# Mixture-of-experts blocks of a two-layer model: rows gathered and results added per tile, by tokens found with one-hot products

## Chip, cores and metric

One core of a Trainium2 chip. The metric is the device time of one execution of the whole program, in microseconds (us).

## What is computed

A small language model tower over 2 x 1024 tokens (T = 2048) with rows of D = 192, float32: embedding, attention, block 0 of experts, a Mamba layer, attention, an MLP, block 1 of experts. The two expert blocks matter here. Block 0 sends each token to the one expert of 8 with the largest logit; block 1 to the two best of 4, weighted by a softmax of the two logits.

```python
# block 0
routes = jnp.argmax(probs, axis=-1);  prob_max = jnp.max(probs, axis=-1)
h = jax.nn.gelu(jnp.einsum('td,edf->etf', xt, W1) + b1[:, None, :], approximate=False)
y = jnp.einsum('etf,efd->etd', h, W2) + b2[:, None, :]
out = jnp.take_along_axis(y, routes[None, :, None], axis=0)[0] * prob_max[:, None]
# block 1
topv, topi = jax.lax.top_k(logits, TOPK);  gates = jax.nn.softmax(topv, axis=-1)
for e in range(NEXP):
    he = jax.nn.gelu(xm @ exp_w1[e] + exp_b1[e], approximate=False)
    moe_out = moe_out + comb[..., e:e + 1] * (he @ exp_w2[e] + exp_b2[e])
return x + moe_out
```

xt and xm are layer-normalized rows; the result is added to the rows before normalization (H here; in block 1 also to rows that were kept in DRAM as H_KEPT since before the second attention).

## The kernel before

The program is raw code for each engine: a list PHASES of stages, in which every engine runs its own function with explicit semaphores; between two stages an engine drains. H holds the 2048 rows in SBUF as 16 blocks of 128. There are NT = 15 tiles of R = 256 rows in block 0 and 19 in block 1, enough that each expert's rows can start at a tile boundary whatever the routing; slots that no token fills are padding.

An expert block goes in three parts.

**Routing.** `router_pe` computes the logits (32 products, L765), `router_dve` picks experts, and with two products (L768, L769) counts tokens; from this it works out for every token its slot (SLF, cast to SLOT at L840) and for every tile its expert (TE, `tile_experts`, L845). Then `router_pool` scatters the normalized rows XT from SBUF into the DRAM buffer XSORT, 128 rows for an indirect DMA on GpSimd (L869): 16 in block 0, 32 in block 1, where each token has two slots. XSORT was filled with zeros ahead (in `attn_sp`). Beside it the gates are turned (L772), multiplied with the biases b2 (L779), and the products are added to H (L863).

**Tiles.** `tile_steps` runs the first two tiles, a loop over pairs and the last three. GpSimd (`moe_pool`) loads 192 KB a tile from XSORT (L935), two tiles ahead, when the buffer is free (`tile_turned`). TensorE (`moe_pe`) in the body of tile j turns tile j + 2 (L955), computes the first layer of tile j + 1 (L967) and the second layer of tile j in two halves of 128 rows (L978). ScalarE does the GELU. SP (`moe_sp`) loads the weights of tile j + 2, chosen by its expert (L896). VectorE (`moe_dve`) copies each half from PSUM into YB (L1039), and SP stores 192 KB to the DRAM buffer YSORT (L924). TensorE's first turn waits until L863 is through.

**Combining.** `combine_pool` waits until all tiles are stored and gathers the rows of each token from YSORT (L1047), 16 or 32 indirect DMAs; `combine_dve` multiplies each by its gate and adds it to H (L1056). In block 0 it takes the statistics of the next normalization (L343) with it. In block 1 SP first loads the kept rows back and VectorE adds them (L1311, L1315), and `store_sp` stores H to the output in four parts (L1261).

```python
for n in range(TOPK[l] * NB):
    pool.indirect_dma_start(XSORT[l], bass.IndirectOffsetOnAxis(ap=SLOT[:, n:n + 1], axis=0), XT[:, n % NB, :], None)
pool.wait_ge(sem(f"scattered{l}"), 16 * TOPK[l] * NB)
```

Of the kernel before, what the change touches and what calls it, by code (L numbers as in the profile page):

```python
# [5 lines left out]
F32 = mybir.dt.float32  # L6
# [7 lines left out]
P = 128  # L14
# [24 lines left out]
for _n in ("bq0", "bk0", "ln1_g", "ln1_b", "bq1", "bk1", "ln2_g", "ln2_b"):  # L39
# [11 lines left out]
    "counted", "slots_ready", "tile_experts", "xt_evac", "tile_turned", "y_evac", "y_stored0", "y_stored1", "combined",  # L51
    "b2_added", "b2_weighted", "bo_added", "cxT_ready", "cx_turned", "k_taken", "max_whole", "exp_router", "gates", "gates_rows",
    "gates_turned", "kq_0", "kq_1", "kq_2", "kq_3", "ln_done", "ln_dve", "ln_root", "ln_scaled", "ln_turned",
# [21 lines left out]
def build(nc, A, out):  # L75
    ctx = ExitStack()
    with ctx:  # L77
# [39 lines left out]
        b2 = [sb(f"b2{l}", [E, D], F32) for l, E in enumerate((E0, E1))]  # L117
# [3 lines left out]
        iota = sb("iota", [P, max(NT)], F32)  # L121
# [70 lines left out]
        GT = at([P, NB, E0], F32)  # L192
# [16 lines left out]
        YGT = at([P, 2 * NB, D], F32)  # L209
# [3 lines left out]
        GTT = at([E0, T], F32)  # L213
# [21 lines left out]
        XSORT = [dram(f"xsort{l}", [NT[l] * R, D], F32) for l in range(2)]  # L235
        YSORT = [dram(f"ysort{l}", [NT[l] * R, D], F32) for l in range(2)]
# [3 lines left out]
        def barrier(eng, k):  # L240
# [10 lines left out]
                 (wr[0][:, :, :], A["wr0"]), (wr[1][:, :, :], A["wr1"]), (b2[0][:, :], A["b20"]), (b2[1][:, :], A["b21"]),  # L251
# [437 lines left out]
        def attn_sp(sp, l):  # L689
# [33 lines left out]
            if l == 0:  # L723
                sp.wait_ge(sem("zeros_set"), 1)
                for n in range(2):
                    sp.dma_start(XSORT[n].rearrange("(j p) d -> p j d", p=P), zrow[:, :].unsqueeze(1).broadcast_to([P, NT[n] * R // P, D]))\
                      .then_inc(sem("rows_zeroed"), 16)
# [32 lines left out]
        def router_pe(pe, l, n):  # L760
# [9 lines left out]
            pe.wait_ge(sem("gates"), 1)  # L770
            for b in range(NB):
                last = pe.transpose(PS[0:E, 1 + b // 4, b % 4 * P:(b % 4 + 1) * P], GT[:, b, 0:E], ident[:, :])  # L772
                if b % 4 == 3:
                    last.then_inc(sem("gates_turned"), 1)
            for b in range(NB):
                pe.wait_ge(sem("gates_rows"), b // 4 + 1)
                if b >= 3:
                    pe.wait_ge(sem("b2_added"), b - 2)
                pe.matmul(PS[:, 5 + b % 3, 0:D], GTT[0:E, b * P:(b + 1) * P], b2[l][:, :], start=True, stop=True)\  # L779
                  .then_inc(sem("b2_weighted"), 1)  # L780
# [689 lines left out]
```

## Time and profile before

| | us |
|---|---|
| median of 3 runs | 1587.99 (1584.09 to 1590.22) |
| the profiled execution, its time | 1586.31 |
| its span in the profile | 1584.4 |
| TensorE busy | 1274.6 (80% of the span) |
| VectorE busy | 798.7 (50%) |
| ScalarE busy | 690.0 (44%) |
| GpSimd busy | 281.4 (18%) |

How to read the profile: times count from the start of the span. PE is TensorE's products, PEld its weight loads, DVE VectorE, ACT ScalarE, POOL GpSimd, SP the engine that issues most DMAs; a q behind a name is the engine's queue of instructions that do no arithmetic. A float32 product stands as two instructions in the trace. "Arena" is the one large SBUF buffer in which most tiles lie. An issue of an indirect DMA on POOL is shown with the time in which GpSimd builds it; its landing comes later.

### The profile page before, as it was taken

The page shows a single profiled execution, that of the slowest core. Times are in us where ns is not written, and L with a number is a line of the kernel's source. Part 1 is how long each engine was busy: PE and PEld are TensorE (multiplying, and loading weights), DVE is VectorE, ACT ScalarE, POOL GpSimd, SP SyncE. Part 2 cuts the span into 40 slices and gives each one's busy share as a digit, 9 for nine tenths or more (in the row PEclk, how much of TensorE's full clock was granted, in tenths as well). Part 3 has the DMA queues.
Part 4 walks back from the last instruction along what each step waited for, and adds up shares of the span by engine and source line. Part 5 has one row for each costly group of instructions (what it writes and reads, how often), then busy time and mean ns, then how long its engine had stood idle before and what let it go on. Part 6 is the DMA issues. An engine that isn't in the chain of part 4 may idle for free. (4 is left out here: it accounts for less than half of the span.)

```text
span 1584.4 us, 23993 instructions
## 1 busy us (share of the span) xinstructions
PE 1274.6 (80%) x7712; PEld 738.7 (47%) x7712; DVE 798.7 (50%) x1746; ACT 690.0 (44%) x943; POOL 281.4 (18%) x470
## 2 busy tenths in 40 slices
PE   3859999999976999383495999999999961999960
PEld 2422333333375999331251333333355751899960
DVE  3857888888552000244775888888840141000012
ACT  3505666666722333044060666666663220444310
POOL 3530110000004000310071000110001016000026
PEclk9967999999975999787595999999999965999985
DMA  5130111111314565202022011111001013465533
GB/s 83 45 115 20 33 31 30 30 30 31 113 58 131 155 169 153 70 1 60 40 78 82 27 32 34 32 30 30 21 1 31 1 42 104 114 166 172 173 119 107
DMA packets 67756, 110.69 MB, mean 70 GB/s; under 512 B 19448, under 2 KB 41356, under 8 KB 67436
## 3 DMA queue, kind: packets, MB, share of 16 engines
q1 hardware_dynamic: 60220, 92.62, 19.9%
q0 software_dynamic: 7296, 16.66, 4.2%
q8 instruction: 36, 0.59, 0.2%
q10 hardware_dynamic: 176, 0.59, 0.1%
q14 instruction: 28, 0.23, 0.1%
HBM read 78.60 MB, written 30.93 MB: 69 GB/s over the span
## 5 line engine op out<-in xcount | busy, mean ns | idle before, releaser
L638 DVE TENSOR_REDUCE arena<-PS 128x1 f32<-128x512 f32 x768 | 491.0, 683 | 109.9 <-PE PS L504 106.9
L584 ACT ACTIVATE arena<-PS 128x1024 f32<-128x1024 f32 x384 | 391.2, 1023 | 184.9 <-PE PS L514 183.3
L504 PE MATMUL PS<-arena 96*128 96x512 bf16 x768 | 305.0, 406 | 67.8 <-DMA arena<-qparts 28.2
L514 PE MATMUL PS<-arena 99*128 99x512 bf16 x768 | 232.4, 386 | 3.4 <-ACT arena L584 1.5
L504 PEld LDWEIGHTS PS<-arena 96*128 96x128 bf16 x768 | 72.6, 98 | 297.8 <-DVE arena L638 204.2
L526 PE MATMUL PS<-arena 128*32 128x256 f32 x3072 | 206.7, 387 | 0.1
L1039 DVE COPY arena<-PS 128x192 f32<-128x192 f32 x68 | 24.3, 358 | 349.1 <-PE PS L978 349.1
L967 PE MATMUL PS<-arena 96*128 96x256 f32 x816 | 185.4, 383 | 0.2 <-ACT arena L1007 0.2
L967 PEld LDWEIGHTS PS<-arena 96*128 96x128 f32 x816 | 154.2, 192 | 21.9 <-issue 0.8
L978 PE MATMUL PS<-arena 128*128 128x192 f32 x816 | 137.9, 326 | 0.0
L978 PEld LDWEIGHTS PS<-arena 128*128 128x128 f32 x816 | 134.3, 190 | 1.7
L526 PEld LDWEIGHTS PS<-arena 128*32 128x32 f32 x3072 | 80.4, 109 | 116.2 <-ACT arena L584 56.4
L1017 ACT ACTIVATE arena<-PS,arena 128x256 f32<-128x256 f32 x204 | 96.3, 472 | 78.3 <-PE PS L967 78.2
L605 POOL TENSOR_TENSOR arena<-arena,ones 128x8 bf16<-128x8 f32 x48 | 9.7, 202 | 573.6 <-DVE arena L643 573.6
L514 PEld LDWEIGHTS PS<-arena 99*128 99x128 bf16 x768 | 70.4, 99 | 58.4 <-issue 13.6
L377 PE MATMUL PS<-ident,arena 128*96 128x128 f32 x160 | 29.5, 365 | 70.0 <-DVE arena L354 70.0
L869 POOL DMA_INDIRECT xsort<-arena x48 | 46.8, 975 | 173.6 <-DVE arena L840 159.6
L1047 POOL DMA_INDIRECT arena<-ysort,arena x48 | 49.3, 1028 | 99.7 <-DMA ysort<-arena 85.7
L935 POOL DMA_DIRECT2D arena<-xsort x34 | 24.4, 718 | 239.1 <-PE PS L955 224.6
L1007 ACT ACTIVATE arena<-PS,c 96x256 f32<-96x256 f32 x38 | 19.2, 556 | 105.8 <-PE PS L955 105.8
L377 PEld LDWEIGHTS PS<-ident,arena 128*96 128x96 f32 x160 | 25.7, 170 | 74.5 <-issue 42.6
L955 PE MATMUL PS<-ident,arena 128*96 128x128 f32 x136 | 22.1, 290 | 43.4 <-DMA arena<-xsort 43.4
(160 smaller groups left out, 1182.9 us busy)
## 6 DMA issues: line engine op xcount, KB each, us to landing
arena<-in_moe_w SPq DMA_DIRECT2D x68, 576.0 KB, 4.3
arena<-xsort POOLq DMA_DIRECT2D x34, 192.0 KB, 4.8
ysort<-arena SPq DMA_DIRECT2D x34, 192.0 KB, 4.1
kparts<-arena SPq DMA_DIRECT2D x24, 192.0 KB
qparts<-arena SPq DMA_DIRECT2D x24, 192.0 KB
arena<-kparts SPq DMA_DIRECT2D x48, 96.0 KB
arena<-qparts SPq DMA_DIRECT2D x48, 96.0 KB
xsort<-zrow SPq DMA_DIRECT2D x1, 3648.0 KB, 22.1
```

The lines of the kernel that those rows point to most:

```text
L377: last = pe.transpose(PS[0:DH, j, q * P:(q + 1) * P], XT[:, b, k * DH:(k + 1) * DH], ident[:, :])
L504: pe.matmul(PS[:, SQ_BANK[x % 2][half], :], KQ[1][s][0:KA, qb * P:(qb + 1) * P], KQ[0][s][0:KA, half * 512:(half + 1) * 512], start=True, ...
L514: last = pe.matmul(PS[:, 2 + 2 * (x % 2) + half, :], KQ[0][s][:, kb * P:(kb + 1) * P], KQ[1][s][:, half * 512:(half + 1) * 512], start=Tru ...
L526: last = pe.matmul(PS[VW * j:VW * (j + 1), 7, 0:S // 4], VS[:, s, kb, :], PR[:, x % 8, j * (S // 4):(j + 1) * (S // 4)], start=kb == 0, st ...
L584: act.activation(PR[:, x % 8, :].rearrange("p (a b) -> p a b", a=2), PS[:, 2 + 2 * (x % 2):4 + 2 * (x % 2), :], ACT.Exp).then_inc(sem("k_t ...
L638: v.tensor_reduce(MH[:, s, qb, half:half + 1], PS[:, SQ_BANK[x % 2][half], :], AX, ALU.max).then_inc(sem("max_part"), 1)
L869: pool.indirect_dma_start(XSORT[l], bass.IndirectOffsetOnAxis(ap=SLOT[:, n:n + 1], axis=0), XT[:, n % NB, :], None)\
L935: pool.dma_start(XIN[:, x % 2, :, :], src.rearrange("(r p) d -> p r d", p=P)).then_inc(sem(f"x_loaded{l}_{x % 2}"), 16)
L967: last = pe.matmul(PS[:, 2 + n % 4, 0:R], W1s[:, s, k, f * P:(f + 1) * P], XTT[:, s, k, :], start=k == 0, stop=k == 1)
L978: last = pe.matmul(PS[:, 6 + r, 0:D], HT[:, s, f, r * P:(r + 1) * P], W2s[:, s, f, :], start=f == 0, stop=f == FC - 1)
L1017: act.activation(HT[:, s, f, 0:R], PS[:, 2 + (6 * x + f) % 4, 0:R], ACT.Gelu, bias=B1s[:, s, f:f + 1])\
L1047: pool.indirect_dma_start(YGT[:, n, :], None, YSORT[l], bass.IndirectOffsetOnAxis(ap=SLOT[:, n:n + 1], axis=0))\
```

## The change

The slots are no longer used to move rows; the kernel finds the token (and gate) of every slot instead. Slot s is split into s >> 7 (its group of 128, column of a tile half) and s & 127 (its partition). For each of the 16 or 32 blocks of assignments, VectorE makes a one-hot row of the low part (OLO, 128 wide) and a right side RHS with two parts: the one-hot of the high part times (token - T - low part), and times the gate. TensorE sums these products over all blocks in one PSUM bank (16 products of 60 columns, 32 of 76). What comes out is, for each slot, its token and its gate; an empty slot gets the number of one of 128 zero rows behind the real ones.

SP stores XT once to XROWS and H once to HROWS (in block 1 after the kept rows are added, which moves to the routing). GpSimd gathers 128 rows at a time from XROWS by token, two for a tile, and after each half of the second layer adds the 128 results to HROWS with an indirect DMA that accumulates. As a token's rows may stand in several tiles in block 1, each adding DMA waits until the one before it has landed. VectorE adds the bias b2 of the tile's expert (loaded per tile by SP) and multiplies by the gate. XSORT, YSORT, their zeroing, the bias products and the combining stage go; block 0 loads H back from HROWS, block 1 copies HROWS to the output from DRAM to DRAM.

```diff
@@ router_pe
-            pe.wait_ge(sem("gates"), 1)
...
-                last = pe.transpose(PS[0:E, 1 + b // 4, b % 4 * P:(b % 4 + 1) * P], GT[:, b, 0:E], ident[:, :])
...
-                pe.matmul(PS[:, 5 + b % 3, 0:D], GTT[0:E, b * P:(b + 1) * P], b2[l][:, :], start=True, stop=True)\
+            KB, w = TOPK[l] * NB, 4 * NT[l]
+            for n in range(KB):
+                pe.wait_ge(sem("slot_onehot"), n + 1)
+                last = pe.matmul(PS[:, 7, 0:w], OLO[:, n, :], RHS[:, w * n:w * (n + 1)], start=n == 0, stop=n == KB - 1)
+            last.then_inc(sem("slots_placed"), 1)
@@ router_dve
-            v.tensor_copy(SLOT[:, 0:KB], SLF[:, 0:KB]).then_inc(sem("slots_ready"), 1)
+            c(v.tensor_copy(slot, SLF[:, 0:KB]))
+            c(v.tensor_scalar(hi, slot, 7, None, ALU.logical_shift_right))
+            c(v.tensor_scalar(lo, slot, P - 1, None, ALU.bitwise_and))
+            c(v.tensor_copy(hif, hi))
+            c(v.tensor_copy(lof, lo))
+            c(v.tensor_tensor(val, tokc[:, 0:KB], lof, ALU.subtract))
+            c(v.tensor_tensor(eq, iota[:, 0:w].unsqueeze(1).broadcast_to([P, KB, w]), deep(hif), ALU.is_equal))
+            c(v.tensor_tensor(rhs[:, :, 0], eq, deep(val), ALU.mult))
...
+            c(v.tensor_tensor(rhs[:, :, 1], eq, deep(GK[:, :, :].rearrange("p k b -> p (k b)")[:, 0:KB]), ALU.mult))
+            for n in range(KB):
+                v.tensor_scalar(OLO[:, n, :], iota[:, :], LOF[:, n:n + 1], None, ALU.is_equal).then_inc(sem("slot_onehot"), 1)
...
+            v.wait_ge(sem("slots_placed"), 1)
+            v.tensor_scalar(TOK[:, 0:w], PS[:, 7, 0:w], tokc[:, 2 * NB:2 * NB + 1], None, ALU.add).then_inc(sem("tokens_ready"), 1)
+            v.tensor_copy(GSL[:, 0:w], PS[:, 7, w:2 * w]).then_inc(sem("gates_placed"), 1)
+            if l == 1:
+                v.wait_ge(sem("h_back"), 16)
+                v.tensor_tensor(H[:, :, :], H[:, :, :], HK[:, :, :], ALU.add).then_inc(sem("h_whole"), 1)
@@ router_sp
+            sp.wait_ge(sem("ln_scaled"), NB)
+            sp.dma_start(by_block(XROWS[l]), XT[:, :, :]).then_inc(sem("rows_stored"), 16)
+            if l == 0:
+                sp.dma_start(by_block(HROWS[l]), H[:, :, :]).then_inc(sem("h_stored"), 16)
@@ moe_sp
+            def last_bias(e, s):
+                sp.dma_start(B2s[:, s, :], W[3][bass.ds(e, 1)].broadcast_to([P, D])).then_inc(sem(f"mlp_v{s}"), 16)
...
-                sp.wait_ge(sem("y_evac"), 4 * i + 2 * (x + 1))
...
-                sp.dma_start(dst.rearrange("(r p) d -> p r d", p=P), YB[:, x % 2, :, :]).then_inc(sem(f"y_stored{x % 2}"), 16)
+                    sp.wait_ge(sem("y_biased"), 4 * i + 2 * (x + 1))
+                    last_bias(e, x % 2)
@@ moe_pool
+            def gather(j):
+                for r in range(2):
+                    c = 2 * j + r
+                    pool.indirect_dma_start(XIN[:, j % 2, r, :], None, XROWS[l], bass.IndirectOffsetOnAxis(ap=TOK[:, c:c + 1], axis=0))\
+                        .then_inc(sem(f"x_loaded{l}_{j % 2}"), 16)
+
+            def add_rows(j, r):
+                c = 2 * j + r
+                pool.wait_ge(sem("y_evac"), c + 1)
+                if c:
+                    before = (c - 1) // 2
+                    pool.wait_ge(sem(f"y_added{l}_{before % 2}"), 32 * (before // 2) + 16 * ((c - 1) % 2 + 1))
+                pool.indirect_dma_start(HROWS[l], bass.IndirectOffsetOnAxis(ap=TOK[:, c:c + 1], axis=0), YB[:, j % 2, r, :], None,
+                                        compute_op=ALU.add).then_inc(sem(f"y_added{l}_{j % 2}"), 16)
...
+            gather(0)
+            gather(1)
+            pool.wait_ge(sem("tile_turned"), 1)
+            gather(2)
+            pool.wait_ge(sem("h_stored"), 16)
+            for j in range(NT[l]):
+                if j + 3 < NT[l]:
+                    pool.wait_ge(sem("tile_turned"), j + 2)
+                    gather(j + 3)
+                add_rows(j, 0)
+                add_rows(j, 1)
@@ moe_dve
-                    v.tensor_copy(YB[:, s, r, :], PS[:, 6 + r, 0:D]).then_inc(sem("y_evac"), 1)
+                    v.tensor_tensor(YB[:, s, r, :], PS[:, 6 + r, 0:D], B2s[:, s, :], ALU.add).then_inc(sem("y_biased"), 1)
+                    v.wait_ge(sem("y_biased"), 4 * i + c + 1)
+                    v.tensor_scalar(YB[:, s, r, :], YB[:, s, r, :], gate(i, c), None, ALU.mult).then_inc(sem("y_evac"), 1)
@@ combining and store
+        def combine_sp(sp):
+            rows_added(sp, 0)
+            for g in range(NG):
+                sp.dma_start(H[:, 4 * g:4 * g + 4, :], by_block(HROWS[0])[:, 4 * g:4 * g + 4, :]).then_inc(sem("h_loaded"), 16)
...
+            rows_added(sp, 1)
...
-                sp.dma_start(out[g * G:(g + 1) * G].rearrange("(b p) d -> p b d", p=P), H[:, 4 * g:4 * g + 4, :]).then_inc(sem("stored"), 16)
+                sp.dma_start(out[g * G:(g + 1) * G], HROWS[1][g * G:(g + 1) * G]).then_inc(sem("stored"), 16)
```

Two places in the order of instructions. First GpSimd's queue in block 1, before, with what each row waits for (x31 is a count; from L877 to L877 is the loop over pairs of tiles):

```order
L869 DMA xsort<-arena 4864x192 [waits cleared,phase_left,rows_zeroed,slots_ready]
L869 DMA xsort<-arena 4864x192 x31
L935 DMA arena<-xsort 128x2x192 [waits scattered1]
L935 DMA arena<-xsort 128x2x192
L935 DMA arena<-xsort 128x2x192 [waits tile_turned] x2
```

and in the change (L948 gathers, L957 adds):

```order
L948 DMA arena<-xrows,arena 128x192 [waits cleared,phase_left,tokens_ready,rows_stored,rows_zeroed]
L948 DMA arena<-xrows,arena 128x192 x3
L948 DMA arena<-xrows,arena 128x192 [waits tile_turned]
L948 DMA arena<-xrows,arena 128x192
L948 DMA arena<-xrows,arena 128x192 [waits tile_turned,h_stored]
L948 DMA arena<-xrows,arena 128x192
L957 DMA hrows<-arena 2176x192 [waits y_evac]
L957 DMA hrows<-arena 2176x192 [waits y_added1_0,y_evac]
L948 DMA arena<-xrows,arena 128x192 [waits tile_turned]
L948 DMA arena<-xrows,arena 128x192
```

The 32 scatters ahead of the first load are gone, four gathers stand ahead of the tiles, and from then on adding DMAs, each behind the landing of the one before, stand between the gathers of later tiles in one queue.

Second, TensorE in block 1 between the counting products and the first turn, before:

```order
L769 MATMUL PS<-arena,ones 128x128
L772 MATMUL PS<-ident,arena 4x128 [waits gates]
L772 MATMUL PS<-ident,arena 4x128 x15
L779 MATMUL PS<-b,arena 128x192 [waits gates_rows] x3
L779 MATMUL PS<-b,arena 128x192 [waits b2_added,gates_rows] x13
L955 MATMUL PS<-ident,arena 96x128 [waits x_loaded1_0,b2_added,gates_rows]
```

and in the change:

```order
L776 MATMUL PS<-arena,ones 128x128
L780 MATMUL PS<-arena 128x76 [waits slot_onehot] x32
L983 MATMUL PS<-ident,arena 96x128 [waits x_loaded1_0,gates_placed]
```

Two groups of 16 that ran beside the scatters went, and 32 products came on which the first gather depends.

## Rows read from the trace of the kernel before

**Rows 1.** The page: busy time by engine.

```profile
PE 1274.6 (80%) x7712; PEld 738.7 (47%) x7712; DVE 798.7 (50%) x1746; ACT 690.0 (44%) x943; POOL 281.4 (18%) x470
```

**Rows 2.** The chain of waits, block 1: start us, us, what.

```profile
1299.03 1.06 POOL xsort L869
...
1338.67 2.33 DMA xsort<-arena
1341.02 2.67 POOLq L1278
...
1532.52 1.99 DMA ysort<-arena
1534.78 1.01 POOL arena L1047
...
1577.23 2.68 DMA arena<-ysort,arena
```

**Rows 3.** Timeline, block 0's head: start us, us, engine, line, [idle before].

```profile
476.70 0.18 DVE L840 CAST arena<-arena 128x16 int32<-128x16 f32 x1
...
504.56 0.66 PEld L955 LDWEIGHTS PS<-ident,arena 128*96 128x96 f32 x4 [0.31 <-DMA arena<-xsort]
```

**Rows 4.** Timeline, VectorE in block 1's routing.

```profile
1294.77 0.29 DVE L827 COPY arena<-PS 128x128 f32<-128x128 f32 x1 [1.37 <-PE PS L769]
...
1298.56 0.18 DVE L840 CAST arena<-arena 128x32 int32<-128x32 f32 x1
```

**Rows 5.** Timeline, TensorE at the start of block 1's tiles.

```profile
1348.20 0.66 PEld L955 LDWEIGHTS PS<-ident,arena 128*96 128x96 f32 x4 [0.34 <-DMA arena<-xsort]
```

**Rows 6.** Timeline, one pass of block 0's tile loop.

```profile
521.06 0.60 PE L955 MATMUL PS<-ident,arena 128*96 128x128 f32 x4
...
528.85 0.36 DVE L1039 COPY arena<-PS 128x192 f32<-128x192 f32 x1 [7.23 <-PE PS L978]
...
530.60 0.60 PE L955 MATMUL PS<-ident,arena 128*96 128x128 f32 x4
```

**Rows 7.** Timeline, end of block 1.

```profile
1526.36 0.36 DVE L1039 COPY arena<-PS 128x192 f32<-128x192 f32 x1 [6.86 <-PE PS L978]
...
1539.47 3.36 DVE L1315 TENSOR_TENSOR H<-H,arena 128x3072 f32<-128x3072 f32 x1 [6.98 <-DMA arena<-h_kept]
1539.88 3.77 POOL L1047 DMA_INDIRECT arena<-ysort,arena  x1 [0.30 <-issue]
```

**Rows 8.** Timeline, VectorE's 16 scalings in block 0's normalization.

```profile
450.51 4.72 DVE L354 TENSOR_SCALAR arena<-H,arena 128x192 f32<-128x192 f32 x16
```

**Rows 9.** Windows: bounds, length, busy us by engine (instructions), PEclk, DMA share, GB/s.

```profile
482.00:492.60 10.60, 10.54 (x33) 10.04 (x32) 5.38 (x16) 0.59 (x1) 7.86 (x10) 0.50 0.77 262
1282.00:1284.00 2.00, 2.00 (x20) 2.00 (x19) 0.00 (x0) 1.47 (x2) 0.00 (x0) 1.00 0.00 0
1286.00:1290.00 4.00, 4.00 (x20) 4.00 (x19) 0.00 (x0) 0.00 (x0) 0.00 (x0) 0.50 0.01 4
```

**Rows 10.** The gathers at L1047, from issue to landing.

```profile
DMA to landing us min/median/max: 2.5/2.6/5.5
```

**Rows 11.** The scatters at L869, from issue to landing.

```profile
DMA to landing us min/median/max: 2.3/2.3/8.1
```

**Rows 12.** DMA issues: engine, count, KB each, median us to landing.

```profile
ysort<-arena SPq DMA_DIRECT2D x34, 192.0 KB, 4.1
...
arena<-h_kept SPq DMA_DIRECT2D x1, 1536.0 KB, 6.3
```

**Rows 13.** Timeline, VectorE at the end of block 0.

```profile
642.98 0.36 DVE L1039 COPY arena<-PS 128x192 f32<-128x192 f32 x1 [6.86 <-PE PS L978]
...
644.87 0.36 DVE L1039 COPY arena<-PS 128x192 f32<-128x192 f32 x1 [1.52 <-PE PS L978]
...
675.11 0.61 DVE L343 BATCH_NORM_STATS2 arena<-H 128x6 f32<-128x192 f32 x2
```

**Rows 14.** The loads at L935, from issue to landing.

```profile
DMA to landing us min/median/max: 2.8/4.8/7.1
```

More of the change, by code:

```diff
@@ L191, in build @@
         SELF = at([P, P], F32)
-        GT = at([P, NB, E0], F32)
+        HIF = at([P, 2 * NB], F32)
+        LOF = at([P, 2 * NB], F32)
+        HII = at([P, 2 * NB], I32)
+        LOI = at([P, 2 * NB], I32)
+        VAL = at([P, 2 * NB], F32)
+        EQ = at([P, 2 * NB * 2 * max(NT)], F32)
+        RHS = at([P, 2 * NB * 4 * max(NT)], F32)
+        OLO = at([P, 2 * NB, P], F32)
+        TOK = at([P, 2 * max(NT)], I32)
+        GSL = at([P, 2 * max(NT)], F32)
+        B2s = at([P, 2, D], F32)
         GK = at([P, 2, NB], F32)
@@ L233, in build @@
         QK = [[dram(f"{n}parts{l}", [NH, 3, HD, S], BF16) for n in "kq"] for l in range(2)]
-        XSORT = [dram(f"xsort{l}", [NT[l] * R, D], F32) for l in range(2)]
-        YSORT = [dram(f"ysort{l}", [NT[l] * R, D], F32) for l in range(2)]
+        XROWS = [dram(f"xrows{l}", [T + P, D], F32) for l in range(2)]
+        HROWS = [dram(f"hrows{l}", [T + P, D], F32) for l in range(2)]
         block = ctx.enter_context(nc.Block())
@@ L1032, in moe_dve, with gate @@
         def moe_dve(v, l):
+            def gate(i, c):
+                return GSL[:, 4 * i + c:4 * i + c + 1] if isinstance(i, int) else GSL[:, bass.ds(4 * i + c, 1)]
             def body(i, x):
@@ L1050, in combine_dve @@
-        def combine_dve(v, l):
-            for n in range(TOPK[l] * NB):
-                k, b = n // NB, n % NB
-                v.wait_ge(sem(f"y_gathered{l}_{n // 4}"), 64)
-                if k:
-                    v.wait_ge(sem("combined"), b + 1)
-                v.scalar_tensor_tensor(H[:, b, :], YGT[:, n, :], GK[:, k, b:b + 1], H[:, b, :], ALU.mult, ALU.add).then_inc(sem("combined"), 1)
-                if l == 0 and b:
-                    v.wait_ge(sem("combined"), b)
-                    stats(v, b - 1)
-            if l == 0:
-                v.wait_ge(sem("combined"), NB)
-                stats(v, NB - 1)
+                    c = 2 * x + r
@@ L1065, in mlp_sp, with combine_dve @@
+        def combine_sp(sp):
+            rows_added(sp, 0)
+            for g in range(NG):
+                sp.dma_start(H[:, 4 * g:4 * g + 4, :], by_block(HROWS[0])[:, 4 * g:4 * g + 4, :]).then_inc(sem("h_loaded"), 16)
+        def combine_dve(v):
+            for b in range(NB):
+                v.wait_ge(sem("h_loaded"), 16 * NG)
+                stats(v, b)
         def mlp_sp(sp, W):
@@ L1351, in attention @@
             ]
-        moe1, combine1 = experts(1, "moe1", "ln2_g", "ln2_b")
         PHASES = [
```

144 lines of the change are left out of this document (51 added, 93 removed).

## The prediction

> **What bounds the kernel now.** I read the page first: TensorE is busy for 80% of the span and GpSimd for 18% [rows 1], so a gain must come from places where TensorE stands still, not from GpSimd's total. Then the chain of waits. In its last 285 us, which is block 1's experts, three stretches follow each other [rows 2]: 32 scatters on GpSimd, from 1299.03 to 1338.67 in 31 steps of 1.28, their landing (2.33), GpSimd's drain between phases (2.67) and the first load; the tile loop on TensorE; and 32 gathers on GpSimd from 1534.78 to 1577.23 with the last landing. Block 0 has the same with 16. The timeline gives the ends of these stretches. Block 0: the cast at L840 starts at 476.70, the second tile is turned at 504.56 [rows 3]. Block 1: 1298.56 and 1348.20 [rows 4, 5]. One pass of the loop takes 530.60 - 521.06 = 9.54 us [rows 6], and the page's rows for TensorE show no hole in it.
>
> **Head of each expert block: the scatters go, a chain on VectorE and TensorE comes.** Six small VectorE steps (L842 to L847 of the change) take a row's 0.18 plus 0.03 between two, 1.3 us. Three wide ones hold 480 elements a partition in block 0 and 1216 in block 1. The rows give 0.29 us for 128 elements [rows 4] and 3.36 for 3072 [rows 7], 1.04 ns an element: 0.69 and 1.45 us each with the gap. The gate steps between them add 0.6 and 0.7. So the first one-hot starts 4.0 us after 476.70, at 480.7, and 6.3 us after 1298.56, at 1304.9. One-hots on VectorE: 16 scalings of 192 elements took 4.72, so at most 0.30 each [rows 8]. TensorE sees two instructions for a float32 product. The router's 20 narrow instructions took 4.0 us at half clock, and 20 took 2.0 at full clock [rows 9]; weight loads limit both, and 60 or 76 moving columns are fewer than the 128 loaded. Its clock was at half at the end of the router's products, it then stands still but for four instructions, and it was at half in 482-492 too [rows 9], so I take 0.42 us for a product: 16 give 6.7, 32 give 13.4. VectorE is faster than that and falls out. With 0.3 to start, 0.5 for the copy to TOK and 0.3 for GpSimd's start, the first gather goes at 488.5 and at 1319.4.
>
> TensorE now turns two tiles after **four** gathers on GpSimd, in the scatters' steps of 1.28: the fourth goes 3.8 us later. In block 1 the change also puts the addition of the kept rows (3072 elements) on VectorE just then. That pair stands in the trace: the addition ran from 1539.47 for 3.36, and the GpSimd issue that began in it took 3.77 [rows 7] instead of about 1.0 [rows 2]. I add 2.8 us; if the two miss each other, block 1 is that much shorter.
>
> The landing of the fourth gather is 2.6 alone (median of L1047) [rows 10]; scatters issued while the first weights streamed took up to 8.1 [rows 11]. The weight loads wait for tile_experts, which now comes behind the one-hots, and two tiles' weights, 2.4 MB at the 262 GB/s of that stretch [rows 9], take 9 us, 487 to 496 in block 0; in block 1 the store of H (1.5 MB) does the same. I take 4.5, nearer to the median than to 8.1, since the load is past its peak. Second tile turned: 488.5 + 3.8 + 4.5 = 496.8 and 1319.4 + 3.8 + 2.8 + 4.5 = 1330.5. Gain 7.8 + 17.7 = **25.5 us**. Weights arrive before that. The products for b2 and their additions cost nothing now, as scatters cover them, and give nothing back. The stores of the rows to DRAM (SP, after ln_scaled) have the router's 64 narrow instructions and the whole chain above as cover; without it each would cost 6.3 us [rows 12]. SP's bias load waits for y_biased, with only the next tile's loads behind it.
>
> **The loop.** TensorE's work is unchanged. VectorE does two steps a half tile, 0.36 + 0.1 + 0.30 = 0.76 instead of 0.36; TensorE waits only for the first, so nothing. The new thing is GpSimd's queue: per tile two gathers and two adding DMAs, and each adding DMA waits for the landing of the one before. Call an adding DMA's issue to landing L and a gather's G. L stands in no row. Alone: not under a plain scatter, 2.3 [rows 11]; not over a gather and a scatter in series, 2.6 + 2.3 - 1.0 for one issue less = 3.9. I take the middle, 3.1, as reading and writing of different rows overlap. In the loop weights stream: the store of two half tiles took 4.1 at the median against 1.99 alone [rows 2, 12], so +2.1 for 192 KB and +1.0 for 96 KB: L = 4.1, G = 3.6; upper end L = 3.9 + 2.1 = 6.0.
>
> From a pass's start: copy at +7.79 [rows 6], first adding DMA at 8.8, second at 9.1 + L, behind it the next pair of gathers at 10.4 + L and 11.7 + L, landed at 11.7 + L + G. Their tile is turned at +19.08. So the loop holds its pace while L + G is up to 7.4 and 2(L + 0.3) up to 9.54, or L up to 4.5. With 7.7 the first misses by 0.3 in two passes: 0.15 x 30 passes = **5 us lost**.
>
> The Trainium skill (DMA: Bandwidth & Descriptors, "Anatomy of one DMA — SWDGE (gpsimd) path") puts a GpSimd DMA at 2.0 us plus its bytes over 436 GB/s, an estimate of 2.2 us for 96 KB. The gather's median of 2.6 is 0.4 above it [rows 10]. Taken for L, it would give the time of rival 1.
>
> **Tail of block 0.** The last two tiles have no loop work between them, and their copies start at 642.98 and follow every 1.9 us, less than L. Four adding DMAs in a chain: 643.9 + 3 x 3.4 + 3.1 = 657.2. Then H is loaded back: 6.3 for 1.5 MB [rows 12] and 0.7 for splitting it in four (an estimate, half of three further steps of SP's), 664.2; 16 statistics at 0.61 for two [rows 13], 5.0: 669.2. Now they end at 675.11 + 0.61 = 675.7. Gain **6.5 us**.
>
> **Tail of block 1.** The same chain from 1526.36 [rows 7]: 1527.3 + 13.3 = 1540.6. Then DRAM to DRAM, 1.5 MB in four DMAs: at least the 6.3 of a one-sided transfer, at most two in series, 12.6; I take 8.5, as both sides stream, with the issues in it. End 1549.2 against 1584.4: gain **35 us**.
>
> **Sum.** 25.5 + 6.5 + 35 - 5 = 62 us. The profiled execution took 1586.31 (span 1584.4), 1.7 below the median of 1587.99, less than the 6 us between the runs. Forecast: 1586.3 - 62 = **1524 us**. A measurement of this kernel can tell 0.5%, 8 us, from no change.
>
> **Rivals.**
> 1. *Adding is as cheap as copying.* L is the scatter's 2.3 alone [rows 11] and 3.3 in the loop. For it: 128 rows of 768 bytes, 8 per DMA engine. Against it: the destination must be read first. Loop loss 0 (gain 5), each tail 4 x 0.8 shorter: 1524 - 5 - 6 = 1513. Chance 0.12.
> 2. *GpSimd's chain of adding DMAs sets the pace moderately*, L = 5.0 in the loop: 2 x 5.3 = 10.6 a tile, 1.06 x 30 = 32 lost, tails 3 longer: 1586.3 - 67 + 32 + 3 = 1554. For it: loads under this traffic took 4.8 at the median [rows 14]. Chance 0.22.
> 3. *The same chain costs more than all gains.* L = 6.0: 12.6 a tile, 3.1 x 30 = 92 lost, tails 4 x 0.8 x 2 = 6 longer: 1586.3 - 67 + 92 + 6 = 1617, slower. It decides from L = 5.5 on, where 30 x 2.06 eats the 62. For it: 8.1 and 7.1 do occur [rows 11, 14]; against it: these are first transfers behind two tiles' weights at once. Chance 0.13.
> 4. *Tokens come late or the copy is slow, evening out.* No row comes near; 0.03 for no change.
> The forecast, L of 3.5 to 4.6, keeps 0.50 and its own range is 1515 to 1540; TensorE at full clock in the one-hot products would take up to 6 us off and lies in it.
>
> **How the numbers follow.** The likeliest case gives 1524. Down, rival 1 with the clock's 6 us and a late-gather margin reaches 1503. Up, rival 2 with L to 5.3 reaches 1580. Rival 3 is left out and a little at either end, 0.2 in all. Faster by over 0.5% (below 1580): 0.12 + 0.50 + 0.22 = 0.84; within: 0.03; slower: 0.13.
>
> **What would show it.** Scatters and final gathers gone; second tile turned 20 us after the cast in block 0 and 32 in block 1, TensorE's 16 and 32 products at 0.42 each at half clock. A pass of 9.5 to 9.8 us; adding DMAs landing 4.1 after issue in the loop, 3.1 at the end. GpSimd's first gather in block 1 near 3.8 us long. If a pass takes over 10 us with TensorE waiting for xrows or VectorE for the adding DMA, rivals 2 or 3 hold; if DRAM to DRAM takes over 13 us, the second tail is wrong.

## The result and the profile of the changed kernel

The changed kernel takes 1627.17 us (median of 4 runs, 1618.92 to 1635.47), the kernel before 1588.72 beside it. The ratio is 1.025, 95% interval [1.019, 1.031]: slower by some 2.5%, where the forecast was 1524 and the range ended at 1580. The profiled execution took 1628.89, its span 1627.0.

The page first: busy time by engine [rows 1], and the row of the adding DMAs (L957): busy time and mean, then the idle time before them and what ended most of it.

```profile
PE 1306.3 (80%) x7712; PEld 763.2 (47%) x7712; DVE 810.4 (50%) x1798; ACT 687.0 (42%) x935; POOL 339.6 (21%) x476
...
L957 POOL DMA_INDIRECT hrows<-arena x68 | 108.5, 1596 | 262.9 <-DMA hrows<-arena 189.6
```

Two things stand out. TensorE's busy time grew by 31.7 us for the same number of instructions, 7712; the windows below show a slower clock for it. And GpSimd stood 263 us before its adding DMAs, 190 of them until an earlier one had landed.

The waits: who waited for what, us in total, times, the longest. TensorE's turn of a tile (L983) stands 83.4 us for gathered rows, some 21 of them in the two heads and 62 in the loop.

```profile
PE PS L983 <- DMA arena<-xrows,arena: 83.4, 18, 11.1
```

I cut both kernels at the same events, the second tile's turn and the first copy of the last tile but one in each block, to see where the time went.

| stage | before | after | gain | forecast |
|---|---|---|---|---|
| head, block 0: cast of the slots to second turn | 27.9 | 22.6 | 5.2 | 7.8 |
| tiles, block 0: to the last tile but one | 138.4 | 179.6 | -41.1 | (both blocks) |
| tail, block 0: to the end of the statistics | 32.7 | 29.8 | 2.9 | 6.5 |
| head, block 1 | 49.6 | 32.6 | 17.0 | 17.7 |
| tiles, block 1 | 178.2 | 237.6 | -59.4 | -5 (both blocks) |
| tail, block 1: to the end of the span | 58.0 | 26.2 | 31.8 | 35 |

The gains outside the loop came to 57 of the 67 us forecast. The loop lost 100.5 instead of 5. The timeline of block 0's start [rows 3] and block 1's [rows 5]:

```profile
477.11 0.17 DVE L842 CAST arena<-arena 128x16 int32<-128x16 f32 x1
...
489.58 1.01 POOL L948 DMA_INDIRECT arena<-xrows,arena  x1 [71.42 <-DVE arena L870]
...
493.41 0.95 POOL L948 DMA_INDIRECT arena<-xrows,arena  x1 [0.30 <-issue]
...
499.73 0.66 PEld L983 LDWEIGHTS PS<-ident,arena 128*96 128x96 f32 x4 [0.25 <-DMA arena<-xrows,arena]
```

```profile
1337.29 13.94 PE L780 MATMUL PS<-arena 128*128 128x76 f32 x64 [10.56 <-DVE arena L863]
...
1351.54 3.35 DVE L874 TENSOR_TENSOR H<-H,arena 128x3072 f32<-128x3072 f32 x1
1352.36 3.46 POOL L948 DMA_INDIRECT arena<-xrows,arena  x1 [121.87 <-DVE arena L870]
...
1362.35 1.92 PE L983 MATMUL PS<-ident,arena 128*96 128x128 f32 x8 [11.12 <-DMA arena<-xrows,arena]
```

In both the gathers (L948) follow the products (L780) of the one-hot rows, and the turn (L983) follows the fourth gather's landing. Then the loop, GpSimd alone, with the idle time before each issue. L957 is the adding DMA, L948 the gather.

```profile
527.16 1.62 POOL L957 DMA_INDIRECT hrows<-arena  x1 [0.30 <-issue]
534.78 1.58 POOL L957 DMA_INDIRECT hrows<-arena  x1 [6.00 <-DMA hrows<-arena]
536.67 1.02 POOL L948 DMA_INDIRECT arena<-xrows,arena  x1 [0.30 <-issue]
```

The first half's DMA is issued at 527.16, the second's only at 534.78, after a step of 7.6. The gathers of a later tile, which stand behind both in the queue, come from 536.67 on. TensorE's turn at 542.62 then has waited 4.28 us for them. From issue to landing, all 68 adding DMAs of the changed kernel:

```profile
DMA to landing us min/median/max: 3.4/3.6/7.8
```

That row mixes two kinds. Taken apart, the 34 first halves land in 6.4 us at the median and the 34 second halves in 3.5. SP issues the second-layer weights (W2) of one tile at a time between 0.9 us after the first half's add and 2 us before it, and the first-layer weights (W1) of the next tile 1.6 to 2.4 us behind W2; the second half's add comes late in these loads or behind them. The chain of waits of block 1 shows the same as a closed ring, which repeats six times between 1432 and 1593:

```profile
1432.55 5.84 DMA hrows<-arena
...
1438.43 0.73 issue
1439.15 1.58 POOL hrows L957
...
1442.35 4.88 DMA arena<-xrows,arena
...
1447.36 1.08 PE PS L983 x4
1448.44 7.71 PE PS L995 x24
1456.15 1.97 PE PS L1006 x12
...
1459.24 6.28 DMA hrows<-arena
```

The first half's add lands (5.84), GpSimd wakes (0.73) and issues the second (1.58), then two gathers; the last lands (4.88), TensorE turns that tile, computes the first layer of another and half of a second layer (L1006 x12), and the next add in the ring starts, 26.7 us after the first. One round is two tiles, 19.08 in [rows 6] and 26.7 here. It has GpSimd's queue and a late gather in it, not the second add's landing.

Last, the windows of the two tile stretches (columns as in [rows 9]), of the changed kernel and then of the kernel before:

```profile
499.70:679.30 179.60, 153.49 (x743) 137.29 (x743) 17.73 (x53) 52.84 (x106) 67.64 (x52) 0.90 0.50 121
1363.20:1600.80 237.60, 201.48 (x951) 179.36 (x951) 23.44 (x68) 73.49 (x153) 88.19 (x68) 0.88 0.49 120
542.60:545.00 2.40, 2.38 (x8) 2.08 (x9) 0.00 (x0) 0.59 (x1) 0.00 (x0) 0.50 0.85 247
```

```profile
504.60:643.00 138.40, 138.40 (x743) 127.71 (x743) 9.32 (x27) 52.73 (x106) 9.24 (x13) 0.99 0.52 149
1348.20:1526.40 178.20, 178.00 (x951) 164.02 (x951) 12.21 (x35) 72.55 (x153) 12.10 (x17) 0.98 0.53 151
```

Of the 100.5 us lost, TensorE stood still for 62 (26.1 and 36.1, against 0.2 before) and was busy 38.6 longer (15.1 and 23.5) for the same instructions. The granted clock is 0.90 and 0.88, where it was 0.99 and 0.98. Right behind the wait of 4.28 at 542.62 it was 0.50, the lower of TensorE's two levels, 1.2 GHz. The ring above shows it too: 24 instructions of L995 take 7.71 us there, and 5.20 in the chain of the kernel before. So a long stall is paid twice. A short one need not be: after the wait of 1.53 at 528.61 the clock was 1.00 and the turn took 0.64, against 1.09 at 542.62.

### The profile page after: what moved, and what is told of

Same layout as the page of the kernel before. It is cut to its first block and busy times, and to the rows that moved or that the text cites. A ratio compares the mean times of both kernels' runs of the same rounds, so it can differ in the third digit from the quotient of the medians.

```text
span 1627.0 us, 24012 instructions
## 1 busy us (share of the span) xinstructions
PE 1306.3 (80%) x7712; PEld 763.2 (47%) x7712; DVE 810.4 (50%) x1798; ACT 687.0 (42%) x935; POOL 339.6 (21%) x476
## 5 line engine op out<-in xcount | busy, mean ns | idle before, releaser
L1070 DVE TENSOR_TENSOR arena<-PS,arena 128x192 f32<-128x192 f32 x68 | 24.4, 358 | 394.9 <-PE PS L1006 394.9
L995 PE MATMUL PS<-arena 96*128 96x256 f32 x816 | 216.9, 430 | 0.3 <-ACT arena L1034 0.3
L995 PEld LDWEIGHTS PS<-arena 96*128 96x128 f32 x816 | 177.6, 221 | 31.3 <-issue 1.0
L957 POOL DMA_INDIRECT hrows<-arena x68 | 108.5, 1596 | 262.9 <-DMA hrows<-arena 189.6
L1006 PE MATMUL PS<-arena 128*128 128x192 f32 x816 | 137.9, 326 | 0.0
L1006 PEld LDWEIGHTS PS<-arena 128*128 128x128 f32 x816 | 134.3, 190 | 1.8
L948 POOL DMA_INDIRECT arena<-xrows,arena x68 | 69.9, 1029 | 222.7 <-DVE arena L870 193.3
L983 PE MATMUL PS<-ident,arena 128*96 128x128 f32 x136 | 26.7, 334 | 83.4 <-DMA arena<-xrows,arena 83.4
L385 PE MATMUL PS<-ident,arena 128*96 128x128 f32 x160 | 31.0, 379 | 65.7 <-DVE arena L362 65.7
L1034 ACT ACTIVATE arena<-PS,c 96x256 f32<-96x256 f32 x38 | 19.2, 556 | 140.5 <-PE PS L983 140.5
L385 PEld LDWEIGHTS PS<-ident,arena 128*96 128x96 f32 x160 | 27.1, 177 | 70.3 <-issue 39.3
L983 PEld LDWEIGHTS PS<-ident,arena 128*96 128x96 f32 x136 | 17.8, 150 | 89.6 <-issue 70.8
```

Of the source, the lines that this page charges most:

```text
L385: last = pe.transpose(PS[0:DH, j, q * P:(q + 1) * P], XT[:, b, k * DH:(k + 1) * DH], ident[:, :])
L948: pool.indirect_dma_start(XIN[:, j % 2, r, :], None, XROWS[l], bass.IndirectOffsetOnAxis(ap=TOK[:, c:c + 1], axis=0))\
L957: pool.indirect_dma_start(HROWS[l], bass.IndirectOffsetOnAxis(ap=TOK[:, c:c + 1], axis=0), YB[:, j % 2, r, :], None, compute_op=ALU.add).t ...
L983: last = pe.transpose(PS[0:DH, s, k * R + r * P:k * R + (r + 1) * P], XIN[:, s, r, k * DH:(k + 1) * DH], ident[:, :])
L995: last = pe.matmul(PS[:, 2 + n % 4, 0:R], W1s[:, s, k, f * P:(f + 1) * P], XTT[:, s, k, :], start=k == 0, stop=k == 1)
L1006: last = pe.matmul(PS[:, 6 + r, 0:D], HT[:, s, f, r * P:(r + 1) * P], W2s[:, s, f, :], start=f == 0, stop=f == FC - 1)
```

## The experiments

After the result I held **theory A**: the weight streams beside the transfers stretch them, and since the second half's DMA waits for the first's, that goes straight into GpSimd's queue and makes the gathers behind it late. Its rivals stand in the expectations: among them that it is the adding as such, and, for the later runs, that the first add has its own reason to be long, or that any stream of weights does it. Diffs are against the changed kernel.

**e1, plain writes in place of the adds.** The output then lacks the sums: rows are overwritten.

```diff
-pool.indirect_dma_start(HROWS[l], ..., YB[:, j % 2, r, :], None, compute_op=ALU.add)
+pool.indirect_dma_start(HROWS[l], ..., YB[:, j % 2, r, :], None)
```

> Part left out: the indirect DMA of each half tile writes its 128 rows over HROWS instead of adding to them, so the output lacks the rows that were there; waits, queues and bytes written stay. In the changed kernel the first half's adding DMA takes 7.3 us from issue to landing in the loop and 4.0 with nothing beside it. Theory A (the wait for the landing, which stands in GpSimd's queue ahead of the next gathers, sets the pace; the weights streaming beside it make most of the 7.3): the plain write lands in about 5.5 to 6 in the loop and 2.3 to 2.6 alone, a tile gets some 1.5 us shorter, span about 1570 to 1585. Rival C (reading the old rows is what costs, beside the weights too): landing under 4.5 in the loop, the pace back at 9.5 to 9.8 us, span under 1545.

Measured: 1521.44 us in one run, span 1519.6. The time is where the rival that blames adding had it. The timeline of a tile's two writes, with the loads of W2 (573.95) and of the next tile's W1 (575.72), and then the landing of the write that was issued at 576.25:

```profile
573.11 1.00 POOL L957 DMA_INDIRECT hrows<-arena  x1 [1.74 <-DVE arena L1071]
573.95 0.33 SPq L910 DMA_DIRECT2D arena<-in_moe_w  x1
...
575.72 0.33 SPq L910 DMA_DIRECT2D arena<-in_moe_w  x1
...
576.25 0.98 POOL L957 DMA_INDIRECT hrows<-arena  x1 [2.14 <-DMA hrows<-arena]
...
582.65 1.00 POOL L957 DMA_INDIRECT hrows<-arena  x1 [2.86 <-DVE arena L1071]
```

```profile
DMA to landing us min/median/max: 5.6/5.6/5.6
```

The step from first to second half is 3.1 us where the add's was 7.6. But the weights don't spare a plain write. The second half's, issued with both loads under way, lands after 5.6 us, against 2.3 for one with nothing beside it: 3.3 more. So theory A's landing of 5.5 to 6 did come, in the other half. The first half's write, issued 0.8 before W2, has landed after 2.4, ahead of the stream, and 2.4 is the median of all first halves; that they would be caught too is what theory A had wrong. (Over all 68 the landing is 3.2 at the median, 2.3 to 6.3, which mixes the two cases.) The gathers now wait for the short landing only, and the two steps, 3.1 and 6.4, fit in a pass of 9.54. Nor is it the number of DMAs in the queue, which is unchanged.

**e2, adds without the weight stream.** Weights and biases are loaded for the first two tiles only and used for all tiles; the other loads of them are left out. (In e1 and e2 the values are wrong, so block 1 may route its tokens differently; the number and size of tiles and transfers stay.)

```diff
 def body(i, x):
-    if there(i, x + 2, l):
-        ...
+    pass
...
-pe.wait_ge(sem(f"mlp_w{s}"), 32 * i + 32 * (x // 2 + 1))
+pe.wait_ge(sem(f"mlp_w{s}"), 32)
...
-pe.wait_ge(sem(f"mlp_v{s}"), 32 * i + 32 * (x // 2 + 1))
+pe.wait_ge(sem(f"mlp_v{s}"), 32)
```

> Part left out: SP loads weights and biases for the first two tiles of each block only; all later tiles compute with these. Adding DMAs, gathers and their waits stay as in the changed kernel. Theory A: with no other traffic the adding DMA lands 4.0 us after issue in the loop as at the end of a block, L + G = 4.0 + 2.6 is under 7.4, TensorE no longer waits for gathers, a tile takes 9.5 us, span 1525 to 1535. Rival C (adding costs the 7 us by itself in the loop): landing stays at 6 to 7, span over 1580.

Measured: 1526.67 us in one run. All 68 adding DMAs of this run, from issue to landing, and one tile's pair:

```profile
DMA to landing us min/median/max: 3.5/3.6/3.8
```

```profile
570.59 1.63 POOL L948 DMA_INDIRECT hrows<-arena  x1 [1.21 <-DVE arena L1063]
574.96 1.58 POOL L948 DMA_INDIRECT hrows<-arena  x1 [2.75 <-DMA hrows<-arena]
```

They land in 3.5 to 3.8, every one (4.0 was expected), and the step is 4.4. So adding alone doesn't make 7.6 either: it takes **both**, an add and the weights beside it. In size the two costs come near a plain sum: an add alone lands in 3.6 and the weights put 3.3 on a write in e1, which makes 6.9. The step of 7.6 less the 0.75 for waking is 6.9 too, and the first halves' median is 6.4. What makes both necessary is the timing. Where W2 is issued 0.8 to 0.9 us behind the first half's transfer, e1's plain write lands in 2.4, before the stream reaches it; the change's add, 1.3 longer by itself, is still on its way and lands in 5.2 to 6.5. And it is the first half's landing that the next gathers wait for.

**e3, the gathers ahead in the queue.** The gathers of tile j + 4 now stand before the adds of tile j; there is a tile more of slack between a late add and TensorE.

```diff
+pool.wait_ge(sem("tile_turned"), 2)
+gather(3)
 for j in range(NT[l]):
-    if j + 3 < NT[l]:
-        pool.wait_ge(sem("tile_turned"), j + 2)
-        gather(j + 3)
+    if j + 4 < NT[l]:
+        pool.wait_ge(sem("tile_turned"), j + 3)
+        gather(j + 4)
```

> Only the order in GpSimd's queue changes: the gathers of tile j + 4 stand ahead of the adding DMAs of tile j instead of behind them. Theory A: TensorE's wait for xrows (101 us in all) goes, and the chain of adding DMAs is what is left, two landings and 0.6 us a tile, about 7.3 + 4.2 + 0.6 = 12.1 us or less if the landings get shorter away from the gathers; span 1560 to 1605 with VectorE now waiting for the adding DMA. Rival B (the DMA engines are simply too full for gathers, adding and weights together): gathers still late, span within 1% of 1627.

Measured: 1587.24 us (10 runs, 1579.69 to 1597.42), ratio to the kernel before 1.000 [0.997, 1.002]. That is 40 us off the change by order alone. The waits show what is left:

```profile
DVE arena L1072 <- DMA hrows<-arena: 140.5, 17, 11.2
...
PE PS L985 <- DMA arena<-xrows,arena: 48.0, 15, 11.4
```

TensorE's wait for rows fell from 83.4 to 48.0, and a new one came: VectorE, 140.5 us until an add has landed, as the result buffer of two tiles ago isn't free. The chain of waits in block 1 has lost TensorE altogether:

```profile
1418.48 5.18 DMA hrows<-arena
...
1428.90 5.32 DMA hrows<-arena
```

Add behind add, with a pair of gathers in every second gap, 10.4 us from one tile's first add to the next one's: the chain itself is the bound. So late gathers and the chain are two conditions, as the prediction had them, and both were broken; the first hid the second.

**e4, the two halves side by side.** The rows of a tile go to one expert, and a token has a slot with an expert once at most, so its two halves never hold the same token; only the padding rows coincide, and here each half has 128 of its own. The second half's add then needs no wait for the first's; a tile's first half waits for both of the tile before.

```diff
-XROWS = [dram(f"xrows{l}", [T + P, D], F32) for l in range(2)]
+XROWS = [dram(f"xrows{l}", [T + 2 * P, D], F32) for l in range(2)]
...
-if c:
-    before = (c - 1) // 2
-    pool.wait_ge(sem(f"y_added{l}_{before % 2}"), 32 * (before // 2) + 16 * ((c - 1) % 2 + 1))
+if j and r == 0:
+    pool.wait_ge(sem(f"y_added{l}_{(j - 1) % 2}"), 32 * ((j - 1) // 2) + 32)
```

> The two halves of a tile hold different tokens, so with separate padding rows for the second half (three small VectorE steps more, 0.6 us a block, and 128 more zero rows) the second adding DMA no longer waits for the first; the first waits for both of the tile before. GpSimd's order stays. Theory A: the second is issued 2 us after the first, the next gathers 4 to 5 us earlier than now, a tile takes 9.5 to 9.8 us, span 1525 to 1550. Rival B: the two landings overlap and each takes twice as long, over 9 us, span over 1600.

Measured: 1522.18 us (4 runs, 1520.47 to 1523.34), ratio 0.958 [0.956, 0.960], a little below what I had expected of it. A wait between two DMAs was worth 105 us. All its adding DMAs, then one tile's pair and the two tile stretches:

```profile
DMA to landing us min/median/max: 3.5/6.8/8.6
```

```profile
567.41 1.63 POOL L965 DMA_INDIRECT hrows<-arena  x1 [3.86 <-DVE arena L1080]
569.35 1.59 POOL L965 DMA_INDIRECT hrows<-arena  x1 [0.30 <-issue]
```

```profile
499.60:641.90 142.30, 141.04 (x743) 128.90 (x743) 17.88 (x52) 52.83 (x106) 67.52 (x52) 0.98 0.62 153
1318.10:1499.90 181.80, 179.91 (x951) 164.11 (x950) 23.35 (x68) 72.59 (x153) 88.14 (x68) 0.98 0.63 157
```

The adds are no faster, 6.8 us at the median; they are only no longer in series. The lengthening is by the weights and not by the two adds running at once: at the end of block 1, where no weights stream, the same overlapping pairs land in 3.5 to 3.6. The tile stretches are 142.3 and 181.8, within 4 us each of the kernel before, and the clock is back at 0.98.

**e5 and e6, the second-layer weights (W2) moved.** SP issues W2 of tile j + 2 after the first add of tile j has landed (e5), or after both (e6).

```diff
 sp.wait_ge(sem("mlp_down"), 4 * i + 2 * (x + 1))
+sp.wait_ge(sem(f"y_added{l}_{x % 2}"), 32 * i + 32 * (x // 2) + 16)
 second_layer(e, x % 2)
```

(e6 has `32 * i + 32 * (x // 2 + 1)` there.)

> SyncE issues the second-layer weights (W2) of tile j+2 only after the first of the two adding transfers of tile j has landed, where it issued them together with it; all else as in the change. Theory A (a read-and-add transfer is stretched by the W2 stream that starts in the same instant): the lengthening moves with the load. First-half adds land in 4.0 to 4.6 us (7.3 in the change), second-half adds, now beside the W2 stream, in 6 to 8; the sum of the two is as before or little less, so the time stays within 1.5% of the change, 1605 to 1635 us. Theory B (the first-half add is long for a reason of its own, being the first after an idle queue): first halves stay at 7 and second halves at 4. Theory C (any weight stream does it, the first-layer one of the next tile as well): both halves lie at 5.5 or more, and the time is above 1640.

> As the run before, but SyncE issues W2 of tile j+2 only after both adding transfers of tile j have landed. Theory A: both adds land in 4.0 to 4.6 us, the pair takes some 8.9 us with its issues, the gathers of tile j+3 are in POOL's queue 3 us earlier than in the change, and the time falls to 1530 to 1575 us; the first-layer load of the next tile, which stands behind W2 in SyncE's order, comes some 6 us later and has about 5 us of room. Theory C (any weight stream does it): the pushed-back first-layer load now meets the next tile's first add, which stays at 6 or more, and the time stays at 1600 or above. Rival D: the late weights become TensorE's wait (waits of the first-layer products on their weights over 50 us in sum, none to speak of in the change), and the time is above 1640.

Measured for e5: 1613.0 us in one run, in theory A's range. The timeline, with both engines' issues:

```profile
563.73 1.63 POOL L958 DMA_INDIRECT hrows<-arena  x1 [4.31 <-DMA hrows<-arena]
...
567.40 0.33 SPq L910 DMA_DIRECT2D arena<-in_moe_w  x1
...
568.15 1.58 POOL L958 DMA_INDIRECT hrows<-arena  x1 [2.79 <-DMA hrows<-arena]
...
576.79 1.63 POOL L958 DMA_INDIRECT hrows<-arena  x1 [4.44 <-DMA hrows<-arena]
```

The first half's step is now 4.4 (563.73 to 568.15), and W2 starts at 567.40, with W1 of the next tile behind it as always. The second half, issued beside them, holds back the next tile's add until 576.79, a step of 8.6. Taken apart, first halves land in 3.6 us at the median and second halves in 7.3. **The lengthening moved with the loads**, from one half to the other; theory B, that the first add is slow as such, falls.

Measured for e6: 1645.18 us (4 runs), ratio 1.038 [1.034, 1.041]. That is outside what I expected under theory A (1530 to 1575), and the misses are instructive:

```profile
548.55 0.33 SPq L910 DMA_DIRECT2D arena<-in_moe_w  x1
...
550.33 0.34 SPq L910 DMA_DIRECT2D arena<-in_moe_w  x1
...
550.71 1.63 POOL L958 DMA_INDIRECT hrows<-arena  x1 [1.85 <-DVE arena L1073]
...
557.65 1.59 POOL L958 DMA_INDIRECT hrows<-arena  x1 [5.31 <-DMA hrows<-arena]
```

```profile
PE PS L996 <- DMA arena<-in_moe_b: 47.3, 17, 4.7
```

W2 is issued at 548.55, W1 of the next tile, pushed back in SP's order, at 550.33, and the next tile's first add at 550.71 meets both: a step of 6.9. Less the 0.75 for waking it landed in 6.2. W2 was issued 2.2 before it and W1 0.4; beside e1's plain write of 576.25, which took 5.6, it was 2.3 and 0.5. Beside the same traffic, then, an add lands 0.6 later than a plain write, less than the 1.3 between them alone. Only every second tile's first add meets the loads so; the others land in 3.6, which is also the median of all first halves, so theory C (6 or more) holds for half of them. And TensorE now waits for weights too, 47 us where there was nothing to speak of, which is rival D (over 50 expected) in the main. Which of W1 and W2 does how much the run doesn't tell, as the two came together in e5 and e6 alike. At the end of each block, where W2 comes alone, an add took 5.0 us (in the change, 1592.71) and a plain write 3.7 and 4.0 (e1): about 1.5 more than with nothing beside it, for either kind. Two loads of 576 KB a tile at a median of 4.6 us (DMA issues of the changed kernel) and two chained adds at 4.4 make 18 us one after the other, against a pass of 9.54: moving the loads is no remedy.

**e7, e3 and e4 together.** The edits are those two.

> The two edits of the runs e3 and e4 together: the second half's add doesn't wait for the first half's, and the gathers of tile j+4 stand ahead of the adds of tile j in POOL's queue. If the queue order still costs something once the halves overlap (25 us of TensorE's waits on gathered rows were left in e4), the time is 1508 to 1518 us. If those 25 us are waits at the heads of the two blocks, which both orders have, it is the same as e4, 1519 to 1525 us. If early gathers meet the adds on the queue (as in e3, where POOL waited 161 us for adds), it is 1525 to 1540.

Measured: 1522.06 us (4 runs, 1517.17 to 1524.33), ratio 0.957 [0.955, 0.960], the same as e4. Once the halves overlap, the queue's order costs nothing that can be measured; what is left of TensorE's waits for rows is mostly at the heads, the longest 11.4 us.

**e8, the head alone.** Tokens by one-hot products and gathers per tile, but results stored in slot order and gathered back at the end, as before; bias and gate per tile. The gathers stand early in the queue, as in e3.

```diff
-pool.indirect_dma_start(HROWS[l], ..., compute_op=ALU.add).then_inc(sem(f"y_added{l}_{j % 2}"), 16)
...
+sp.wait_ge(sem("y_evac"), 4 * i + 2 * (x + 1))
+sp.dma_start(dst.rearrange("(r p) d -> p r d", p=P), YB[:, x % 2, :, :]).then_inc(sem(f"y_stored{x % 2}"), 16)
...
+def combine_pool(pool, l):
+    ...
```

> Only the token part of the change: tokens by the product of one-hot rows, rows gathered per tile (four tiles ahead of use in POOL's queue); the results are stored in slot order, gathered back and combined after the last tile as in the kernel before, with bias and gate still applied per tile. Nothing is added in DRAM. Theory: the heads give 22 us (5.2 and 17 by the stages of the change's trace), the tile loop costs nothing (gathers of 2.5 to 3.5 us in a free queue), the tails keep their old length less the gate multiplications, so 1560 to 1572 us. Rival: the per-tile gathers themselves cost the loop (their packets beside the weights), 1575 us or more. Rival: the two gate instructions per tile on VectorE lengthen the evacuation, and TensorE waits on its result banks, 1580 or more.

Measured: 1559.68 us (4 runs, 1558.98 to 1561.22), ratio 0.982 [0.980, 0.984], at the lower end of the first theory's 1560 to 1572. Its tile stretches, the whole of TensorE's time:

```profile
498.80:638.40 139.60, 139.60 (x743) 128.44 (x742) 17.70 (x53) 52.83 (x106) 24.79 (x26) 0.98 0.54 156
1326.40:1503.20 176.80, 176.80 (x950) 163.38 (x951) 23.11 (x68) 71.68 (x151) 31.54 (x34) 0.99 0.56 161
```

139.6 and 176.8 us against 138.4 and 178.2 before: the per-tile gathers and the gate instructions are free. So the change splits in two. Its token part is worth 28.6 us (1588.31 to 1559.68). Its adding part, with the change's order of the queue, costs 67 us (1559.68 to 1627.17), and it gains 38 with the halves side by side and e8's order (e7, 1522.06).

## Why the prediction was wrong

- **The heads: right in mechanism.** The products took 7.08 and 13.94 us for 16 and 32, 0.44 each at half clock (0.42 forecast). The fourth gather went 3.8 us after the first in block 0. In block 1 the gather beside the addition of H took 3.46 us (3.8 forecast) against 3.35 of the addition, as [rows 7] had shown for another pair. The Trainium skill (SBUF — State Buffer, "Who interferes with whom") has a VectorE instruction with two SBUF inputs contend with a GpSimd instruction that reads SBUF; the trace agrees, as the gather reads its indices there, 3.46 against 1.01 in block 0. Mis-sized in block 0 by 2.5: the first gather came 12.5 us after the cast instead of 11.8, and the last landed 6.3 after its issue instead of 4.5, beside the first weights. In block 1 that landing was 4.5.
- **The step that failed: L in the loop, by its surcharge for the weights.** The term was L = 4.1: 3.1 alone and 1.0 for streaming weights, half of the 2.1 read at a store of 192 KB, for half the bytes. Alone an add lands in 3.6 at the median (e2), 0.5 off. Beside the weights the first half's lands in 6.4 at the median, a surcharge of 2.8 where the sum had 1.0, and e1 has 3.3 for a plain write of the same 96 KB. So the two costs did add up, and it was the second term that was mis-sized; no row stood behind halving it by bytes. It falls on one half of each tile: the second half's add, behind the loads, lands in 3.5. The trace of the kernel before had the right size. Its loads at L935, which GpSimd issues too, took 2.8 to 3.1 where no weights streamed, and from 1400 to 1490, in block 1's loop, from issue to landing:

```profile
DMA to landing us min/median/max: 3.9/5.5/7.1
```

  That is 2.6 more at the median, and an estimate of 3.1 + 2.6 = 5.7 from it would have lain beyond the 5.5 from which the prediction itself let the loss eat all gains. Its upper end of 6.0, with the 2.1 not halved, was near the 6.4. The estimate of 2.2 from the Trainium skill (DMA: Bandwidth & Descriptors, "Anatomy of one DMA — SWDGE (gpsimd) path"), weighed there, would have been lower still: the shortest add of e2 took 3.5.
- **The two conditions** that I wrote down for the loop were the right ones, and both broke. L + G up to 7.4: in the ring it is 5.84 + 0.73 + 4.88, less the 0.3 for waking that the condition had apart, 11.2, so 3.8 too much. Against the forecast's 7.7, L is 1.7 of the excess and G (4.9 beside the weights instead of 3.6) 1.3; waking is the rest. Slow products and turns add 3.1 (7.71 against 5.20 and 1.08 against 0.44 in the chain before), the adding DMA's longer issue 0.6: together 7.5 of the 7.6 by which two tiles are longer. Freed of it, e3 gained 40 us. 2(L + 0.3) up to 9.54: the chain itself, the bound in e3 and gone in e4, worth the other 65: two steps at their medians in the change, 7.1 and 4.5, make 11.6. The step is L + 0.75, not L + 0.3, as the end of block 1 shows:

```profile
1611.33 1.55 POOL L957 DMA_INDIRECT hrows<-arena  x1 [2.75 <-DMA hrows<-arena]
1615.58 1.55 POOL L957 DMA_INDIRECT hrows<-arena  x1 [2.69 <-DMA hrows<-arena]
```

The next is issued 4.3 after the one before, though by the trace it lands in 3.5.

- **The clock was not in the sum.** I priced a stall at its own length. 38.6 of the 100.5 us are TensorE's longer busy time at a lower clock in the stretches with stalls; in e4, without the stalls, the clock was back at 0.98. Whoever forecasts stalls in a stretch at full clock has to add this; here it was 0.6 us for each us of idle time.
- **The tails: right in mechanism, a little short.** Four chained adds, then the transfer of H. The first add goes 2.0 after the copy instead of 0.9, behind an add of the tile before; then come three steps of 4.3 (3.4 forecast) and a landing of 3.5 (3.1). That is 4.1 us more in each. DRAM to DRAM from 1619.14 to the end took 7.9 (8.5 forecast); loading H back in block 0 took 7.3 (7.0 forecast), the statistics behind it 4.3 (5.0).
- **The rivals.** Rival 3 came nearest in number: L = 6.0, two steps of 6.3, 92 us lost, 1617. Its mechanism is right in part. It has both halves long, 12.6 a tile by the chain alone; in e3, where the chain is the bound, a tile took 10.4, nearly rival 2's 10.6, because one half of two is long. The change came to rival 3's price by the first condition and the clock, which rival 3 doesn't have, so its nearness is luck. I gave it 0.13, because the long landings in the trace of before (8.1 and 7.1) belonged to first transfers behind two tiles' weights. For the 8.1, of a scatter, that was so. The 7.1 was misread: it is a load in the middle of block 1's loop, issued at 1443.9, in the row above. In every pass W2 of one tile and W1 of the next stream close together, so what I took for an exception stands in every pass.

**What stays open.** Why two loads stretch a transfer beside them by some 3 us isn't shown. The Trainium skill (DMA: Bandwidth & Descriptors, "Queues, rings and completion order") has each of the 16 DMA engines take turns between its queues, a packet at a time. That fits a cost for both kinds, 3.3 for the plain write in e1 and 2.8 for the add in the change; no run here looks inside a transfer. W1's share and W2's were not told apart beyond the end of each block. How the 65 us between e3 and e4 divide between idle time and clock was not separated by an experiment either.

## What to carry to other kernels

A surcharge for traffic, read from one transfer and halved because another has half the bytes, has no row behind it: read it from transfers of the same engine and about the same size in the same traffic, and take those that meet the traffic apart from those that don't, as a median over both hides it. Ask also what is under way when a transfer is issued: here 1.3 us more of landing time decided whether it met the weights at all. A DMA that waits for the one before puts its whole landing time into its queue and in front of everything behind it; ask first whether the data need that order. Here two halves of a tile can't share a row, and saying so in the padding rows turned 2% slower into 4% faster, without making one transfer faster. The wait between tiles must stay: the Trainium skill (DMA: Bandwidth & Descriptors, "Rules for kernel authors") has an accumulating DMA read its destination and write it later with nothing to hold the bytes between, and two tiles can hold the same token. No run here dropped the wait between tiles.

## What the runs showed of the hardware

- An adding indirect DMA of 128 rows of 768 bytes occupies GpSimd 1.55 to 1.68 us at its issue (the change), a plain one 0.97 to 1.00 (e1).
- It lands in 3.5 to 3.8 us without other traffic (e2), and beside two loads of 576 KB in 6.4 at the median of the change's first halves, in up to 8.6 in e4. The plain one lands in 2.3 alone and in 5.6 with both loads under way (e1). So the weights put about 3 us on either.
- Two adds at once without weights land as fast as one, in 3.5 to 3.6 us (end of e4).
- GpSimd issues a DMA that waits for a landing some 0.75 us after it (0.73 to 0.77 in the changed kernel's chain of waits).
